# Norms inside the blocks of routings, local attention and quantised network; weights split beside the scoring; constant stack lines of one batch

## The chip, the cores and the metric

One Trainium2 chip, one core. The kernel is written by hand in engine queues: each engine (TensorE = PE, VectorE = DVE, ScalarE = ACT, GpSimd = POOL, SyncE = SP) runs its own list of instructions in order and waits on semaphores. The metric is the time of one execution on the device in microseconds (us), the median of several runs.

## What is computed

Four layers on x (8 batches, 256 tokens, 128 channels) with a context of 8 x 1601 keys. Inputs have layer-wise weights; all in float32.

```python
x = x + L0_xcond(layernorm(x), ctx, ctx, tau, delta, ...)   # attention, 16 heads of 8
x = x + L0_ffn(layernorm(x), w1, w2)                        # BitLinear, 128 -> 512 -> 128
x = x + L1_xcond(layernorm(x), ctx, ctx, tau, delta, ...)
x = x + L1_ffn(layernorm(x), gate, w1, w2, w3)              # 8 experts, top 2
x = x + L2_xcond(ctx, layernorm(x), lenS2, pt, W_a, W_c)    # local window attention
x = x + L2_ffn(layernorm(x), gate, gate_up, down)           # 8 experts, softmax, top 2
x = x + L3_xcond(layernorm(x), ctx, ctx, tau, delta, ...)
x = x + L3_ffn(layernorm(x), norm_scale, router, up, down)  # rms norm, 8 experts, adds its input
```
with
```python
scores = einsum('bhqd,bhkd->bhqk', q, k) * tau[:, :, None, None] + delta[:, None, None, :]
p = softmax(scores / sqrt(8));  y = (p @ v) @ Wo.T + bo
quant_act(x) = clip(round(x * s), -128, 127) / s,  s = 127 / clip(max|x|, 1e-5)
quant_weight(w) = clip(round(w / m), -1, 1) * m,  m = clip(mean|w|, 1e-5)
routing: top_k(xn @ gate.T, 2), softmax of the two (L2: softmax of all eight first)
local: score masked outside pt +- 16, softmax, times exp(-(idx - pt)^2 / 128), tanh(cat @ Wc.T)
```

## The kernel before

The program is a row of blocks: setup, attention 0, norm L0f, quantised network, attention 1, norm L1f, routing 1, experts 1, norm L2a, local attention, norm L2f, routing 2, experts 2, attention 3, norm L3f, routing 3, experts 3, finish. A block is a function that opens its own buffers and semaphores, gives each engine a list, and ends with a barrier of all engines and `clear`, in which SP resets each of its semaphores (L263 to L267). Nothing of a block, its loads too, is issued before the block ahead has ended. `x_sb` (16 tiles of 128 tokens) and `xnT` (the normalised x, transposed) stay in SBUF over all blocks.

**Setup** (L213 to L258) loads x, delta (8 x 1601, one row a batch), the identity and tau. It also fills a tensor in DRAM, `key_stacks`, of 8 batches x 16 heads x 32 lines x 1601. A head's 32 lines are 24 lines of its keys (three parts of 8: high, low, high), a line with the high part of delta, one with its low part, and six of ones. SP issues, in this order, four loads, nine transfers of bq stacks (L235), three of zero rows (L239), six of ones from 128 SBUF rows (L241), and the two delta lines (L244), each read from 8 SBUF rows and repeated over the 16 heads. DVE computes delta_high and delta_low first (L253, L255).

**Attention** runs 32 steps (batch x group of 4 heads), in units of 13 chunks of keys. Only attention 0 makes its own first keys; the others find them written by the attention before. At its start, SP loads wk, bk, ctxT (context of a batch, transposed, L513), wq, bq, wv, wo, bv, bo; PE forms the keys (L666); ACT adds the bias, POOL casts to `khigh` and takes `klow`; SP writes the three key parts to `key_stacks` (L518, 16 heads x 8 x 1601 each), and reads back a stack of 4 heads into each of four buffers `kst` (L526, 128 x 1601), which waits for the writes (`stack_out`) and for all constant lines (`rows_out`). In front of the softmax stands a guard: a bound on the largest score. For the first step PE computes 16 guards (L715, two products each) of a group, DVE reduces each (L576), and a join (L585) must follow before the first scores. Between these guards PE also makes the first values from ctxT, in four pieces (V0 to V3; L669, 4, 4, 4 and 1 tiles), behind guards 3, 6, 9 and 12. With V3, SP issues ctxT of batch 1, waits for klow of batch 1, writes its keys, and reloads kst.

**Norm** (`class Norm`, L320 to L384) takes the mean and variance on DVE with squares and roots on ACT, transposes on PE, and copies to xnT on DVE (L353) and ACT (L372). It is a class with parts for each engine. The attentions call the parts inside their block; `norm` (L388 on) wraps them in a block of their own for the five others.

**Quantised network**: ACT takes |xn| (L1061) and, of both weights, |w| with its sum (L1064); DVE reduces to amax (L1095), scales, rounds (L1099 to L1101), PE transposes xq (L1159), then sums the weight totals over partitions (L1162); DVE quantises the weights (L1104 to L1115), ACT copies the transposed xq (L1066), and the first product (L1169) needs both.

**Routing**: SP loads the gate, `number` (0 to 7 in each row) and the first `early` experts' weights. ACT makes `x_high` (L1317), DVE `x_low` (L1258), PE the scores (L1333, 32 matmul records), DVE finds the top two and their shares (L1260 to L1302), ACT does one Exp in the middle of it (L1320 or L1322) and behind that splits the weights of the early experts (L1384), for which POOL takes the low parts (L1388). `early` is 1, 8, 4 for layers 1, 2, 3.

**Local attention**: SP issues seven loads (L1697 to L1703), all on one semaphore `w_in`; DVE computes from them the rows to gather (`place`, L1736 to L1742), POOL gathers 16 windows of 128 context rows (L1711); DVE goes on to gauss and the mask (L1743 to L1759), and then PE turns windows (L1874) and DVE masks them (L1780).

## Time and profile before

| | before |
|---|---|
| median of 3 runs | 2960.18 us |
| runs | 2958.18, 2960.18, 2979.05 us |
| the profiled execution | 2945.23 us |
| its span in the profile | 2943.4 us |
| PE, DVE, ACT, POOL busy | 87%, 76%, 67%, 23% |
| mean DMA rate | 63 GB/s |

The profile is that of one execution, all of whose instructions have a start and an end. "Idle before" is how long an engine stood still ahead of an instruction, and the name behind `<-` is what ended it. An SP row is the issue of a transfer, not its landing; `x4` joins rows that follow each other, and the time is then their sum. `PEq` stands for the sequencer behind a barrier. PEclk is the granted clock of PE, 1.00 for 2.4 GHz.

### The profile page before, as it was taken

The numbers are of one execution on the slowest core, as the hardware profiler recorded it, in microseconds if no ns is written. First come the engines' busy times: TensorE is split into PE (matmuls) and PEld (weight loads), VectorE is DVE, ScalarE is ACT, GpSimd is POOL, SyncE is SP. The second block draws the span as 40 slices with busy tenths as digits, with TensorE's granted clock in tenths as the row PEclk, the third lists the DMA queues.
The fourth block names the chain that finished last, engine by engine and source line by source line (L and its number), as shares of the span: only waits on it lengthen the run. The fifth ranks groups of instructions, "written<-read, shape, count | busy, mean of one in ns | idle before, by whom it ended". The sixth has DMA issues, their size and how long they took to land. (4 is left out here: it accounts for less than half of the span.)

```text
span 2943.4 us, 59425 instructions
## 1 busy us (share of the span) xinstructions
PE 2568.5 (87%) x22335; PEld 1438.4 (49%) x22338; DVE 2237.4 (76%) x3236; ACT 1985.2 (67%) x4003; POOL 671.2 (23%) x621
## 2 busy tenths in 40 slices
PE   1799999998389999999869996568899999998498
PEld 0344444443244444544447775445454444443376
DVE  2688888885778888888568776467788888885687
ACT  1488888886458888888646554335588888886355
POOL 1322222220142222222023111233422222210222
PEclk9799999998569999999869998879799999997599
DMA  5322222221022222222110000000222222220100
GB/s 126 123 91 88 76 79 86 91 91 35 14 103 91 81 77 81 91 91 91 35 62 25 1 1 6 14 23 17 104 91 84 86 81 77 81 80 2 44 1 15
DMA packets 43342, 186.51 MB, mean 63 GB/s; under 512 B 7292, under 2 KB 14204, under 8 KB 43060
## 3 DMA queue, kind: packets, MB, share of 16 engines
q1 hardware_dynamic: 42548, 181.70, 18.8%
q8 instruction: 177, 2.90, 0.4%
q0 software_dynamic: 512, 1.05, 0.1%
q14 instruction: 105, 0.86, 0.1%
HBM read 116.11 MB, written 66.63 MB: 62 GB/s over the span
## 5 line engine op out<-in xcount | busy, mean ns | idle before, releaser
L576 DVE TENSOR_REDUCE L_partmax<-L_guard 128x2 f32<-128x804 f32 x1536 | 1471.7, 994 | 252.2 <-PE L_guard L715 229.0
L866 ACT ACTIVATE L_probs<-L_score 128x512 f32<-128x512 f32 (+1 forms) x2688 | 1365.2, 566 | 298.3 <-PE L_score L730 286.8
L748 PE MATMUL L_o_ps<-L_probs,L_vx 128*32 128x256 f32 (+1 forms) x9984 | 815.1, 399 | 3.2 <-issue 3.1
L730 PE MATMUL L_score<-L_qs,L_kst 32*128 32x256 f32 (+1 forms) x4992 | 748.5, 335 | 3.0 <-ACT L_probs L866 2.6
L715 PE MATMUL L_guard<-L_kst,L_qg 32*128 32x402 f32 x3072 | 693.9, 454 | 44.7 <-DMA L_kst<-key_stacks 17.8
L730 PEld LDWEIGHTS L_score<-L_qs,L_kst 32*128 32x128 f32 (+1 forms) x4992 | 464.7, 182 | 459.3 <-ACT L_probs L866 211.8
L715 PEld LDWEIGHTS L_guard<-L_kst,L_qg 32*128 32x128 f32 x3072 | 288.6, 186 | 180.0 <-issue 103.3
L748 PEld LDWEIGHTS L_o_ps<-L_probs,L_vx 128*32 128x32 f32 (+1 forms) x9984 | 199.8, 109 | 202.7 <-issue 94.8
L1536 ACT ACTIVATE e_gated<-e_g_ps 128x512 f32<-128x512 f32 x224 | 134.2, 599 | 198.8 <-PE e_g_ps L1448 197.9
L925 POOL CAST L_tqh<-L_tq 128x256 fp32r<-128x256 f32 x96 | 38.1, 397 | 995.4 <-ACT L_tq L844 995.0
L1603 DVE TENSOR_TENSOR e_hid<-e_gated,e_l_ps 128x512 f32<-128x512 f32 x224 | 154.0, 687 | 107.4 <-PE e_l_ps L1448 95.9
L1589 DVE TENSOR_TENSOR e_hid_low<-e_hid,e_hid_high 128x512 fp32r<-128x512 f32 x224 | 220.7, 985 | 14.0 <-ACT e_hid_high L1522 13.6
L1562 POOL TENSOR_TENSOR e_xc_low<-e_xc,e_xc_high 128x512 fp32r<-128x512 f32 x96 | 126.2, 1315 | 353.7 <-ACT e_xc_high L1516 353.0
L912 POOL TENSOR_TENSOR L_vx<-L_vc,L_bv 128x416 f32<-128x416 f32 x96 | 101.5, 1068 | 275.4 <-PE L_o_ps L748 164.7
L666 PE MATMUL L_score<-L_ctxT,L_wk 128*128 128x512 f32 x192 | 97.3, 594 | 60.1 <-DMA L_ctxT<-in_ctxT 60.1
L1522 ACT ACTIVATE e_hid_high<-e_hid 128x512 fp32r<-128x512 f32 x224 | 139.5, 623 | 13.1 <-DVE e_hid L1603 13.1
L1388 POOL TENSOR_TENSOR e_w_low<-e_w_stage,e_w_high 128x1536 fp32r<-128x1536 f32 (+2 forms) x24 | 50.7, 2112 | 287.5 <-ACT e_w_high L1384 286.7
L669 PE MATMUL L_score<-L_wv,L_ctxT 128*128 128x128 f32 (+1 forms) x624 | 102.8, 308 | 0.0
L1446 PE MATMUL e_y_ps<-e_hid_high,e_w_high 128*128 128x512 f32 x224 | 97.8, 436 | 5.3 <-DVE e_hid_low L1589 5.1
L669 PEld LDWEIGHTS L_score<-L_wv,L_ctxT 128*128 128x128 f32 (+1 forms) x624 | 82.0, 203 | 29.6 <-issue 21.4
L1446 PE MATMUL e_l_ps<-e_xc_high,e_w_high 128*128 128x512 f32 x224 | 91.6, 409 | 3.1 <-POOL e_xc_low L1562 3.0
L824 ACT ACTIVATE L_kfull<-L_score,L_bk 128x512 f32<-128x512 f32 x96 | 57.7, 602 | 54.3 <-PE L_score L666 54.0
(311 smaller groups left out, 2801.1 us busy)
## 6 DMA issues: line engine op xcount, KB each, us to landing
L_kst<-key_stacks SPq DMA_DIRECT2D x96, 800.5 KB, 4.4
key_stacks<-L_khigh SPq DMA_DIRECT2D x48, 800.5 KB, 6.9
L_ctxT<-in_ctxT SPq DMA_DIRECT2D x26, 800.5 KB, 4.5
key_stacks<-L_klow SPq DMA_DIRECT2D x24, 800.5 KB, 7.6
e_w_stage<-in_L_experts SPq DMA_DIRECT2D x8, 768.0 KB, 4.3
key_stacks<-ones_line SPq DMA_DIRECT2D x6, 800.5 KB
e_w_stage<-in_L_experts SPq DMA_DIRECT2D x8, 384.0 KB, 4.6
e_w_stage<-in_L_experts SPq DMA_DIRECT2D x8, 192.0 KB, 4.5
```

Source lines behind the costliest of these rows:

```text
L576: nc.vector.tensor_reduce(partmax[:, q, 2 * half:2 * half + 2, run], bank(n)[:, :].rearrange("p (a w) -> p a w", a=2)[:, :, 0:RUN], axis=A ...
L669: last = nc.tensor.matmul(ps[0:chunk_rows(chunk), i * P:(i + 1) * P], ctxT[:, keys(chunk)], wv[:, :], start=True, stop=True)
L715: last = nc.tensor.matmul(ps[:, 512 * a:512 * a + RUN], qg[s % 2][rows, q * P:(q + 1) * P], kst[g][rows, RUNS[run]:RUNS[run] + RUN], start ...
L730: done = nc.tensor.matmul(ps[0:chunk_rows(c), (c - 2 * i) * S:(c - 2 * i + 1) * S], kst[s % G][rows, keys(c)], qs[s % 2][rows, :], start=T ...
L748: last = nc.tensor.matmul(o_ps[32 * j:32 * j + 32, 0:S], vx[0:rows, g * J + j, c, :], probs[place][0:rows, c % 2, :], start=c == 0, stop=c ...
L866: nc.scalar.activation(probs[unit % PROBS][0:rows, :, :].rearrange("p c q -> p (c q)")[:, 0:wide], score_ps[n % SBANKS][0:rows, 0:wide], A ...
L1446: nc.tensor.matmul(out, w[0], x[0], start=start, stop=False)
L1522: nc.scalar.activation(hid_high[v % BUFS][:, :], hid[v % 2][:, :], ACT.Copy).then_inc(hid_high_ready, 1)
L1536: nc.scalar.activation(gated[v % 2][:, :], g_ps[v % 2][:, :], ACT.Silu).then_inc(silu_done, 1)
L1562: nc.gpsimd.tensor_tensor(xc_low[e % BUFS][:, :], xc[e % 2][:, :], xc_high[e % BUFS][:, :].bitcast(F32), ALU.subtract).then_inc(xc_low_rea ...
L1589: nc.vector.tensor_tensor(hid_low[v % BUFS][:, :], hid[v % 2][:, :], hid_high[v % BUFS][:, :].bitcast(F32), ALU.subtract).then_inc(hid_low ...
L1603: nc.vector.tensor_tensor(hid[v % 2][:, :], gated[v % 2][:, :], l_ps[v % 2][:, :], ALU.mult).then_inc(hid_ready, 1)
```

## The change

1. The five norms outside the attentions lose their blocks. `Norm` is made inside the block of routing 1, 2, 3, of local attention and of the quantised network, and its parts stand ahead of each engine's list. Routing loads are issued ahead of the norm. Nine semaphores of the norm move with it.
2. Quantised network: no |xn| on ACT; DVE's reduction takes the absolute value itself; PE does the weight totals ahead of the transposes.
3. Routing: ACT splits the early weights right behind x_high, ahead of the wait for the scores; layer 1 has two early experts.
4. Local attention: three of the loads get a semaphore of their own and go first, place is computed ahead of the norm; gauss and the mask follow the norm.
5. Attention: the first values come a tile at a time, one behind each of guards 0 to 12.
6. Setup: constant lines for batch 0 alone; the other seven batches are written by SP in attention 0 behind ctxT of batch 1 (`later_rows`). The bq transfers go to ACT's queue. The first key write is split: 4 heads, then 12; kst0 waits for the first alone.

```diff
+            sp.wait_ge(stepped, 2)
+            for r in range(3 * DK + 2, 32):
+                sp.dma_start(stack[0, :, r, :], ones[0:H, :]).then_inc(m["first_rows_out"], 16)
+            sp.wait_ge(summed, 2)
+            for r, half in ((3 * DK, high), (3 * DK + 1, low)):
+                sp.dma_start(stack[0:1, :, r, :], half[0:1, None, :].bitcast(F32).to_broadcast([1, H, L])).then_inc(m["first_rows_out"], 16)
...
-            for r in range(3 * DK + 2, 32):
-                sp.dma_start(stack[:, :, r, :], ones[:, :]).then_inc(m["rows_out"], 16)
-            sp.wait_ge(summed, 2)
-            for r, half in ((3 * DK, high), (3 * DK + 1, low)):
-                sp.dma_start(stack[:, :, r, :], half[:, None, :].bitcast(F32).to_broadcast([B, H, L])).then_inc(m["rows_out"], 16)
...
+def later_rows(sp, m, stack, ones, high, low):
+    for r, half in ((3 * DK, high), (3 * DK + 1, low)):
+        sp.dma_start(stack[1:B, :, r, :], half[1:B, None, :].bitcast(F32).to_broadcast([B - 1, H, L])).then_inc(m["rows_out"], 16)
+    for r in range(3 * DK + 2, 32):
+        sp.dma_start(stack[1:B, :, r, :], ones[0:(B - 1) * H, :]).then_inc(m["rows_out"], 16)
...
             def write_stacks(b):
                 sp.wait_ge(klow_ready, split(b))
+                if b == 0:
+                    for part, half in enumerate((khigh, klow, khigh)):
+                        sp.dma_start(stack[0, 0:J, part * DK:(part + 1) * DK, :], half[0:ROWS, :].bitcast(F32)).then_inc(first_out, 16)
+                rest = J if b == 0 else 0
...
             def fill_stack(b, g):
-                if split(b):
+                if split(b) and b == g == 0:
+                    sp.wait_ge(first_out, 48)
+                elif split(b):
                     sp.wait_ge(stack_out, 48 * split(b))
-                sp.wait_ge(m["rows_out"], ROWS_OUT)
+                if b == 0:
+                    sp.wait_ge(m["first_rows_out"], ROWS_OUT)
+                else:
+                    sp.wait_ge(m["rows_out"], ROWS_OUT)
...
             for k in range(GUARDS):
                 guard(0, k)
-                if k in FIRST_VALUES:
-                    keys_or_values(FIRST_VALUES[k], 0, SCORE_RING[-1, FIRST_VALUES[k]])
+                if k < KC:
+                    first_value(k)
...
-            dve.wait_ge(absolute, 1)
-            done(nc.vector.tensor_reduce(amax[:, :], sc3, axis=AX.X, op=ALU.max))
+            parts.vector(dve)
+            done(nc.vector.tensor_reduce(amax[:, :], xn3, axis=AX.X, op=ALU.max, apply_absolute_value=True))
...
+            parts.scalar(act)
+            parts.scalar_takes(act)
+            act.wait_ge(parts.by_scalar, 2)
+            act.wait_ge(parts.by_vector, 2)
             nc.scalar.activation(x_high[:, :], m["xnT"][:, :], ACT.Copy).then_inc(x_high_ready, 1)
+            for e in range(early):
+                split_high(e, 0, w_in, w_high_ready)
             act.wait_ge(stepped, steps_to_raise)
...
-            for e in range(early):
-                split_high(e, 0, w_in, w_high_ready)
...
-            dve.wait_ge(w_in, 16 * N_IN)
+            dve.wait_ge(place_in, 16 * 3)
...
             nc.vector.tensor_tensor(place[:, :, :], keyno[:, :, :], offset[:, :, :], ALU.add).then_inc(placed, 1)
+            parts.vector(dve)
+            dve.wait_ge(w_in, 16 * N_IN)
```

SP's queue from setup to the second batch, before (the numbers of lines are those of each kernel's own file):

```order
L235 DMA L_bq_stacks<-in_L_bq_rows 4x32 x9
L239 DMA L_bq_stacks<-zero_rows 4x8x4 x3
L241 DMA key_stacks<-ones_line 128x1601 x6
L244 DMA key_stacks<-delta_high 128x1x1601
L244 DMA key_stacks<-delta_low 128x1x1601
...
L518 DMA key_stacks<-L_khigh 16x8x1601
L518 DMA key_stacks<-L_klow 16x8x1601
L518 DMA key_stacks<-L_khigh 16x8x1601
L526 DMA L_kst<-key_stacks 128x1601 x4
```

and in the changed kernel:

```order
L230 DMA key_stacks<-ones_line 16x1601 x6
L233 DMA key_stacks<-delta_high 16x1x1601
L233 DMA key_stacks<-delta_low 16x1x1601
...
L497 DMA key_stacks<-L_khigh 4x8x1601
...
L500 DMA key_stacks<-L_khigh 12x8x1601
...
L513 DMA L_kst<-key_stacks 128x1601 x4
...
L491 DMA L_ctxT<-in_ctxT 128x1601
L268 DMA key_stacks<-delta_high 112x1x1601
L268 DMA key_stacks<-delta_low 112x1x1601
L270 DMA key_stacks<-ones_line 112x1601 x6
L500 DMA key_stacks<-L_khigh 16x8x1601
```

The constant lines shrink from 128 rows to 16 in setup, and the 112 others stand between ctxT and the key writes of batch 1.

PE's queue in the first attention, guards (`L0_guard<-L0_kst0`, in two banks in turn, four of them ahead of the first values and three between each two pieces) and first values (`L0_score<-L0_wv`), before:

```order
L715 MATMUL L0_guard0<-L0_kst0,L0_qg0 128x402 x2
L715 MATMUL L0_guard1<-L0_kst0,L0_qg0 128x402 x2
...
L669 MATMUL L0_score0<-L0_wv,L0_ctxT 128x128 x4
L715 MATMUL L0_guard0<-L0_kst0,L0_qg0 128x402 x2
...
L669 MATMUL L0_score1<-L0_wv,L0_ctxT 128x128 x4
```

and now (tiles 0 to 3 fill score0, the next four score1):

```order
L715 MATMUL L0_guard0<-L0_kst0,L0_qg0 128x402 x2
L668 MATMUL L0_score0<-L0_wv,L0_ctxT 128x128
L715 MATMUL L0_guard1<-L0_kst0,L0_qg0 128x402 x2
...
L668 MATMUL L0_score1<-L0_wv,L0_ctxT 128x128
L715 MATMUL L0_guard1<-L0_kst0,L0_qg0 128x402 x2
```

A tile of values now stands behind each guard, instead of four tiles behind each third one.

ACT's queue at routing 3, from the copy of the last xnT to the shares, before:

```order
L1317 ACTIVATE e_x_high<-xnT 128x2048
L1322 ACT_TABLE_LOAD
L1322 ACTIVATE r_small<-r_small 128x16
L1384 ACTIVATE e_w_high<-e_w_stage 128x768 x4
L1327 ACTIVATE e_shares<-r_t_ps 16x512 x2
```

and now:

```order
L1323 ACTIVATE e_x_high<-xnT 128x2048
L1393 ACTIVATE e_w_high<-e_w_stage 128x768 x4
L1330 ACT_TABLE_LOAD
L1330 ACTIVATE r_small<-r_small 128x16
L1333 ACTIVATE e_shares<-r_t_ps 16x512 x2
```

The splits went ahead of the Exp (`r_small`), which needs the top two and so the scores.

## Rows read from the trace of the kernel before

**Rows 1.** The list of PE's waits: engine, line, for what; us, times, longest
```profile
PE L_score L666 <- DMA L_ctxT<-in_ctxT: 60.1, 1, 60.1
...
PE L_guard L715 <- DMA L_kst<-key_stacks: 17.8, 1, 17.8
...
PE r_s_ps L1333 <- DMA r_number<-in_numbers: 14.7, 3, 5.0
```

**Rows 2.** Timeline: start, us, engine, line, operation, count, idle before, releaser; the start
```profile
9.56 1.82 DVE L255 TENSOR_TENSOR delta_low<-delta,delta_high 8x1601 fp32r<-8x1601 f32 x1
...
22.04 1.49 DVE L320 TENSOR_REDUCE L_norm_stat<-x_sb 128x10 f32<-128x1280 f32 x1 [10.50 <-PEq L263]
...
71.81 0.61 SPq L518 DMA_DIRECT2D key_stacks<-L_khigh  x1
...
81.80 2.14 SPq L526 DMA_DIRECT2D L_kst<-key_stacks  x4
...
86.53 0.71 PE L715 MATMUL L_guard<-L_kst,L_qg 32*128 32x402 f32 x4 [17.82 <-DMA L_kst<-key_stacks]
```

**Rows 3.** Windows: stretch, us, busy of PE, PEld, DVE, ACT, POOL, PEclk, DMA share, GB/s
```profile
12.00:24.00 12.00, 0.00 (x0) 0.00 (x0) 1.90 (x2) 1.28 (x1) 1.95 (x2) 1.00 0.92 375
...
32.00:56.00 24.00, 0.00 (x0) 0.00 (x0) 1.48 (x4) 0.00 (x0) 0.00 (x0) 1.00 0.51 58
```

**Rows 4.** Timeline: the guard ladder of the first attention
```profile
89.29 0.70 PE L715 MATMUL L_guard<-L_kst,L_qg 32*128 32x402 f32 x2 [0.20 <-DVE L_partmax L576]
...
89.92 2.07 PE L669 MATMUL L_score<-L_wv,L_ctxT 128*128 128x128 f32 x8
...
92.67 2.80 DVE L576 TENSOR_REDUCE L_partmax<-L_guard 128x2 f32<-128x804 f32 x3 [1.63 <-PE L_guard L715]
...
107.42 0.19 DVE L585 TENSOR_REDUCE nm<-L_partmax 128x8 f32<-128x32 f32 x1
```

**Rows 5.** Timeline: from the norm into the quantised network
```profile
741.78 0.96 DVE L335 TENSOR_TENSOR q_xn<-q_xn,L0f_stat 128x768 f32<-128x768 f32 x1
...
746.02 2.29 DVE L1095 TENSOR_REDUCE q_amax<-q_scratch 128x16 f32<-128x2048 f32 x1 [1.51 <-ACT q_scratch L1061]
...
756.25 0.16 DVE L1104 TENSOR_SCALAR q_ws<-q_y_ps 128x2 f32<-128x2 f32 x1 [2.38 <-PE q_y_ps L1162]
...
760.30 0.63 PE L1169 MATMUL q_h_ps<-q_wq,q_xqT 128*128 128x512 bf16 x1 [4.17 <-DVE q_ws L1115]
```

**Rows 6.** Timeline of routing 1; duration (ns min/median/max) of two lines of all routings; routing 2
```profile
1483.83 0.34 SPq L1236 DMA_DIRECT2D r_gate<-in_L_gateT  x1
...
1487.00 7.00 PE L1333 MATMUL r_s_ps<-r_gate,xnT 128*128 128x8 f32 x32 [4.93 <-DMA r_number<-in_numbers]
...
L1298 DVE TENSOR_TENSOR r_share<-r_share,r_small x3: 291/1841/3545, 1499.8 to 2761.1; 128x128 f32<-128x128 f32 x3
...
L1282 DVE TENSOR_TENSOR r_small<-r_small x1: 847/847/847, 1939.2 to 1939.2; 128x16 f32<-128x16 f32 x1
```

**Rows 7.** Timeline, DVE: norm L2a, local attention and the norm behind it
```profile
1812.50 1.49 DVE L320 TENSOR_REDUCE L2a_stat<-x_sb 128x10 f32<-128x1280 f32 x1 [1.69 <-PEq L263]
...
1827.18 0.06 DVE L1734 MEMSET w_floor<- 128x1 f32 x1 [1.09 <-PEq L263]
...
1834.93 0.17 DVE L1743 TENSOR_TENSOR w_gauss<-w_keyno,w_centre 128x16 f32<-128x16 f32 x1
...
1846.82 0.42 DVE L1780 TENSOR_TENSOR w_keysT<-w_dve_ps,w_valid 128x256 f32<-128x256 f32 x1 [2.10 <-PE w_dve_ps L1874]
...
1904.99 1.49 DVE L320 TENSOR_REDUCE L2f_stat<-x_sb 128x10 f32<-128x1280 f32 x1 [2.60 <-PEq L263]
```

**Rows 8.** Timeline: keys and guards of the second batch
```profile
134.41 0.53 SPq L518 DMA_DIRECT2D key_stacks<-L_khigh  x1
...
162.79 3.71 DVE L576 TENSOR_REDUCE L_partmax<-L_guard 128x2 f32<-128x804 f32 x4 [0.15 <-PE L_guard L715]
```

More of the change, by code:

```diff
@@ L129, in rings @@
     score, guard = {}, {}
-    for name in (*first_keys, *FIRST_QUERIES, *FIRST_VALUES.values()):
+    for name in (*first_keys, *FIRST_QUERIES, *FIRST_VALUES):
         score[-1, name] = len(score)
@@ L193, in build @@
         rows = top.enter_context(ExitStack())
-        setup(nc, t, m, stack, sem, sb, rows)
+        fixed = setup(nc, t, m, stack, sem, sb, rows)
         for layer in (0, 1):
-            attention(nc, t, m, stack, layer, {0: 1, 1: 3}[layer])
+            attention(nc, t, m, stack, layer, {0: 1, 1: 3}[layer], fixed)
             if layer == 0:
@@ L385, in tensor, with attention @@
             last.then_inc(self.turned, 1)
-def norm(nc, t, m, tag, rms, xn=None):
-    with ExitStack() as ctx:
-        sems = []
-        def sb(name, shape, dt=F32):
-            return ctx.enter_context(nc.sbuf_tensor(f"{tag}_{name}", shape, dt))
-        def sem(name):
-            sems.append(ctx.enter_context(nc.semaphore(f"{tag}_{name}")))
-            return sems[-1]
-        banks = [ctx.enter_context(nc.psum_tensor(f"{tag}_ps{i}", [P, 4 * P], F32))[:, :] for i in range(4)]
-        parts = Norm(nc, t, m, tag, rms, xn, sb, sem, banks)
-        ctx.callback(clear, nc, sems)
-        block = ctx.enter_context(nc.Block())
-        @block.sync
-        def _(sp):
-            parts.sync(sp)
-        @block.vector
-        def _(dve):
-            parts.vector(dve)
-        @block.scalar
-        def _(act):
-            parts.scalar(act)
-            parts.scalar_takes(act)
-        @block.tensor
-        def _(pe):
-            parts.tensor(pe)
-def attention(nc, t, m, stack, layer, following):
+def attention(nc, t, m, stack, layer, following, fixed):
     tag = f"L{layer}"
@@ L656, in keys_or_values @@
                 c = int(name[1])
-                if c == 0 and (name[0] == "K" or not own_keys):
+                if name == "K0":
                     pe.wait_ge(ctx_in, 16 * b + 16)
@@ L875, in _ @@
                 take_queries(int(name[1]), SCORE_RING[-1, name])
-            for name in FIRST_VALUES.values():
+            for name in FIRST_VALUES:
                 take_values(int(name[1]), 0, SCORE_RING[-1, name])
@@ L984, in quantised_ffn @@
     N_W = HID * D
-    outer = ExitStack()
-    with outer:
-        xn = outer.enter_context(nc.sbuf_tensor("q_xn", [P, TOK], F32))
-        norm(nc, t, m, "L0f", False, xn)
-        ctx = outer
+    with ExitStack() as ctx:
         def sb(name, shape, dt=F32):
@@ L1140, in _, with gelu, take_turned @@
             tiles(dve, ((0, quantise), (ADD_LAG, add)))
+        @block.scalar
+        def _(act):
+            parts.scalar(act)
+            act.wait_ge(w_in, 32)
+            for i in range(2):
+                nc.scalar.activation(h[i][:, :], w[:, i, :], ACT.Abs, accum_out=wsum[:, i:i + 1]).then_inc(summed, 1)
+            act.wait_ge(turned_x, 1)
+            nc.scalar.activation(xqT[:, :], xT_ps[:, :], ACT.Copy).then_inc(xqT_ready, 1)
+            act.wait_ge(stepped, FINAL_STEP)
+            def gelu(n, i):
+                act.wait_ge(h_ready, n + 1)
+                if later(n, 2):
+                    act.wait_ge(hstep, HSTEPS * (n - 1))
+                nc.scalar.activation(h[i % 2][:, :], h_ps[i % 2][:, :], ACT.Gelu, scale=hscale[:, bass.ds(n, 1)]).then_inc(gelu_done, 1)
+            def take_turned(n, i):
+                act.wait_ge(turned, n + 1)
+                nc.scalar.activation(hqT[i % 2][:, :], t_ps[i % 2][:, 0:HID], ACT.Copy).then_inc(hqT_ready, 1)
+            tiles(act, ((0, gelu), (TURN_LAG, take_turned)))
         @block.gpsimd
@@ L1156, in _ @@
         def _(pe):
+            pe.wait_ge(stepped, 2)
+            pe.wait_ge(summed, 2)
+            nc.tensor.matmul(y_ps[0][:, 0:2], ones[:, :], wsum[:, :], start=True, stop=True).then_inc(totals, 1)
             pe.wait_ge(stepped, 9)
@@ L1160, in _ @@
             last.then_inc(turned_x, 1)
-            pe.wait_ge(summed, 2)
-            nc.tensor.matmul(y_ps[0][:, 0:2], ones[:, :], wsum[:, :], start=True, stop=True).then_inc(totals, 1)
             pe.wait_ge(stepped, FINAL_STEP)
@@ L1230, in route @@
         softmax_first = layer == 2
+        parts = Norm(nc, t, m, f"{tag}n", layer == 3, None, lambda n, *shape: sb(f"norm_{n}", *shape), lambda n: sem(f"norm_{n}"),
+                     [bank[:, :] for bank in t_ps])
         ctx.callback(clear, nc, sems)
```

81 lines of the change are left out of this document (45 added, 36 removed).

## The prediction, written before the changed kernel ran

> **What bounds the kernel now.** I read the page first: one core, four layers in series. Each stage ends in a barrier and pays its fill again. In the steady attention stages PE, ACT and DVE overlap, and nothing of the change is in there; so I looked for the stage starts. The list of PE's waits names them [rows 1]: 60.1 us until the first ctxT lands, 17.8 us until the first key stack is back, and 14.7 us in three waits for the routing's r_number. Then the timeline of the start [rows 2] and the windows over it [rows 3]. The reader is to see that the next block starts at 22.04 and then everything stands still: from 32 to 56 us the DMA share is 0.51 and only 58 GB/s move, against 0.92 and 375 GB/s at 12 to 24, when the lines of ones were written from 128 rows. So it is the two delta lines, read from 8 rows of SBUF, that keep the ring busy, with ctxT behind them. After them comes K: stack write at 71.81, reload at 81.80, first guard at 86.53. Last I read the guard ladder [rows 4], the quantised start [rows 5], the routings [rows 6], the local start [rows 7] and the second batch's deadline [rows 8].
>
> **Setup and the first attention.** The delta lines now have 32 destination rows (205 KB) in place of 256 (1.64 MB); ones go from 4.9 to 0.6 MB. The 12 bq transfers go to ACT, idle until the first norm, and are hidden: uncovered they would cost some 8 us. What gates SP is then DVE's delta_low, done at 9.56 + 1.82 = 11.38 [rows 2]; two narrow issues (0.5 each) and 1.1 us of block end follow, so the next block starts near 13.5 (22.04 now). How long do 205 KB from a single row take? At the 58 GB/s of the eight rows [rows 3], 3.5 us; if one row gives an eighth of it, 7.25 GB/s, 28 us. I take 9, the geometric middle, as no row lies nearer. So they land near 21.5, ctxT's 0.8 MB behind them at 375 GB/s with some 2 us of latency near 25: 60.1 − 25.0 = −35.1.
> The Trainium skill's SBUF page (section on door 1, the DMA port swizzle) lets four neighbouring partitions share one port of about 27 GB/s. Eight rows on two ports would give 54 GB/s, which agrees with 58 here; one row alone would give 27 GB/s, or 7.6 us, an estimate from that page that would make the term −36.5.
>
> **The first stack write** is split in 4 and 12 heads, with kst0 waiting for the 4 alone. Now from the write to the guard it is 86.53 − 71.81 = 14.7 us [rows 2], of which 10.0 are the three writes of 0.8 MB. If the 4 heads go over all engines at 375 GB/s, 0.6 MB are out in 1.6 us rather than 6.6, less what three more issues cost on SP: −3.4 in all. If a transfer with 4 outer rows runs on 4 of 16 engines (375/16 = 23.4 GB/s each), it takes 6.5 us, and the 12 heads' three issues (kst's four took 2.14 together [rows 2], these may take 1 to 2 each) and packets stand between it and the reload: +3.9. The row at 32 to 56 speaks for the second: a source of 8 rows held 0.51 of the engines [rows 3]. I take +3.5. First guard: −35.1 + 3.5 = **−31.6**.
> The Trainium skill's page DMA: Bandwidth & Descriptors (section on why a DMA increments its semaphore by 16, and how many engines) takes the largest count up to 16 that divides the slowest dimensions of both sides: 8 for the delta lines, as the share of 0.51 shows, 4 for these writes. Here the rule speaks against an edit of this change.
>
> **The later lines.** SP issues eight transfers of 112 rows at about 69 us, behind ctxT of batch 1. They carry what was taken from setup: 1.43 MB of delta from seven rows (58 GB/s × 7/8: 28 us), 4.3 MB of ones (375 GB/s: 11.5 us), so done near 111. The K write of batch 1 is queued behind them; it is issued at 134.41 now [rows 8], so it could go near 100, but lands near 117, and the reload near 122. The guards of batch 1 begin at 162.79 now [rows 8], in the new kernel near 162.8 − 34.2 = 128.6. Some 6 us of slack: cost 0, hidden by batch 0's attention. Without that cover it would be the whole 40 us.
>
> **The ladder** (three attentions). Four guards, then four value tiles in one piece: a guard's pair takes 89.92 − 89.29 = 0.63, four tiles 2.07, and DVE, at 2.80/3 = 0.93 a guard, waits 1.63 each time [rows 4]. The whole goes from 86.53 to 107.42 = 20.9. Interleaved, a step is 0.63 + 0.52 = 1.15 on PE, above DVE's 0.93: 13 × 1.15 + 3 × 0.93 + 0.5 = 18.3, so −2.6 each, **−7.8** for three. From above it is 0, from below DVE's bound, 16 × 0.93 + 0.71 + 1 = 16.6: −4.3 each. These durations are the rows' own, so the clock stays as it was in them.
>
> **Quantised network.** The norm ends at 741.78 + 0.96 = 742.74; the max starts at 746.02, after a barrier and ACT's Abs [rows 5]. Now it follows at once: −3.3. xq ends at 756.25 − 2.38 = 753.87 and becomes 750.6. Before, DVE then waits 2.38 for the weight total; now the totals are early, so its weight steps (756.25 up to the 760.30 less 0.4) run at 750.6 to 754.2 beside the transposes, and ACT's copy of them ends at 754.5. First product near 755.1 against 760.30 [rows 5]: −5.2. The memset and the identity cast now stand ahead of the norm: +0.4.
>
> **Routings.** PE's three waits for r_number are 14.7 us [rows 1]: barrier, issue and landing (issued at 1483.83, scoring at 1487.00 [rows 6]). Some 0.7 of each is DVE's last copy of xnT, which stays: 12.6 remain. All of it goes, as the loads have the norm's 13 us to land: −4.2 each. POOL's weight splits then no longer fall on DVE's later steps: one and the same operation takes 0.29 undisturbed, 3.54 in layer 1 (so −3.25) and 1.84 in layer 3, where four in a row are hit: 1.53 × 4 = −6.1; in layer 2 it is operations such as the 0.85 for a size that takes 0.17, in all some 3.0 [rows 6, 7]. The splits now start 2 us into the scoring, and where POOL is not done when DVE takes the scores it meets DVE's search for the top two, which is long enough to cover it in layers 1 and 3; layer 2's eight reach 3 to 4 us into a softmax that comes ahead of the search, so I count 2.2 there. Bound from above: the collisions come back at their full price on the next DVE steps, 0. The second weight of layer 1 split early spares 0.8 in the experts. Sum: 1: −8.1, 2: −6.3, 3: −10.3.
>
> **Local attention.** Gauss starts at 1834.93 [rows 7]. Now norm and local start in one block: place's three loads (the routing's two took 3.17 [rows 6], a third some 0.4 more) and seven steps of 0.2 come first and hold the norm back by 5.0; the norm takes 1827.18 − 1.09 − 1812.50 = 13.6, so gauss comes at 1831.2: −3.7. Gathers run beside the norm, so the 2.10 that DVE waits at 1846.82 goes but for some 0.4: −1.7. Together **−5.4**.
>
> **What it costs.** Nine semaphores more in five blocks. The gap ahead of the next block's first operation is 2.60 where 28 are cleared and 1.09 where 9 are [rows 7]: 0.08 each, +0.5 a block (+0.6 in local): q −4.8 + 0.5 = −4.3, routings −7.6, −5.8, −9.8, local −4.8.
>
> **Sum.** −31.6 − 7.8 − 4.3 − 7.6 − 5.8 − 9.8 − 4.8 = −71.7. Against its own execution: 2945.2 − 71.7 = 2873.5. That execution is 15.0 under the median of the runs, so the forecast is 2960.2 − 71.7 = **2888**.
>
> **Rivals.**
> (a) One source row gives only an eighth of eight rows: ctxT 19 to 24 us later, 2912. For it: the 58 GB/s alone. Against: nothing shows that the rows, not what they share, set it. 0.13.
> (b) The 4-head write uses all engines: −3.4 in place of +3.5 and a faster reload, 2880. Against it the share of 0.51. 0.12.
> (c) The later lines end 10 to 20 us after 111 (their writes compete with values, ctxT and K), and batch 1 stalls by 5 to 14: near 2900. 0.06.
> (d) The change does nothing to speak of: the start's wait was not from the lines, and routing collisions only move: above 2931. 0.03.
> (e) Slower: the seven-row delta transfer is confined to one engine. At 58/8 = 7.25 GB/s its 1.43 MB take 197 us, so it lands near 266 + 11 for the ones, and batch 1, due at 128.6, stalls some 150: 2888 + 150 = 3038. It decides once the lines land later than about 190. Against it: the eight-row form used half the engines [rows 3]. 0.04.
>
> **The numbers.** My forecast has 0.62. The range runs from 2874 (b, with a ladder at its lower bound) to 2912 (a); outside lie d, e and the tails of a, 0.2. A measurement of this kernel tells about 1%, 30 us, from no change; faster than 2931 hold my forecast, a, b and c, 0.93; within 1% d, 0.03; slower e, 0.04.
>
> **What would show it.** PE's wait for ctxT near 25, first guard near 55; 18.3 us from there to the join in each attention; the eight later lines done before 120, no wait for L_kst in batch 1; no wait for r_number; the share step (1.84 and 3.54 now) back at 0.29; first product of the quantised network 12.4 after the end of its norm in place of 17.6. The prediction is wrong if ctxT comes after 40, if batch 1's guards wait for a reload, or if the share steps stay long.

## The result and the profile after

| | before | changed |
|---|---|---|
| median | 2964.26 us | 2913.55 us (2909.17 to 2918.01) |
| ratio | | 0.9833, 95% interval 0.9805 to 0.9861 |
| profiled execution, span | 2943.4 us | 2911.7 us |
| mean granted clock of it | 0.912 | 0.900 |

The change is faster by 1.7%, 50.7 us between medians, and not by the 71.7 forecast; 2913.55 lies 1.6 us above the range. Between the two profiled executions it is 31.7 us only. That these two differences disagree by 19 us is part of the result, and the first experiment is on it. The median of the kernel before has one run more than the one that the forecast started from (2960.18); from that one the gain is 46.6 us.

The list of PE's waits (engine, line, for what; us, times, longest), answering to [rows 1]:

```profile
PE L_score L655 <- DMA L_ctxT<-in_ctxT: 23.9, 1, 23.9
...
PE L_guard L715 <- DMA L_kst<-key_stacks: 22.4, 2, 20.6
```

ctxT comes at 23.9 in place of 60.1, and no wait for r_number is left in the list. A second wait for L_kst has appeared.

Two lines of the list of transfers (out and in, count, KB, us from issue to landing), and one window of DMA while the 4-head write runs, ahead of the other 12 heads (stretch, us, busy of PE, PEld, DVE, ACT and POOL, PEclk, DMA share, GB/s):

```profile
key_stacks<-delta_high SPq DMA_DIRECT2D x1, 100.1 KB, 6.1
...
key_stacks<-delta_low SPq DMA_DIRECT2D x1, 100.1 KB, 8.7
```

```profile
36.00:38.00 2.00, 0.00 (x0) 0.00 (x0) 0.00 (x0) 0.00 (x0) 1.76 (x3) 0.50 0.24 80
```

The two delta lines of batch 0, read from one row of SBUF, were issued at 12.21 and 12.88 and had landed at 18.3 and 21.6, 9.4 us in all. The 4-head write keeps 0.24 of the 16 engines busy, about four.

The timeline of the start and the ladder (start, us, engine, line, operation, count, idle before), answering to [rows 2, 4]:

```profile
10.37 1.81 DVE L256 TENSOR_TENSOR delta_low<-delta,delta_high 8x1601 fp32r<-8x1601 f32 x1
...
14.58 1.49 DVE L332 TENSOR_REDUCE L_norm_stat<-x_sb 128x10 f32<-128x1280 f32 x1 [2.23 <-PEq L275]
...
34.55 0.72 SPq L497 DMA_DIRECT2D key_stacks<-L_khigh  x1
...
42.72 7.97 SPq L513 DMA_DIRECT2D L_kst<-key_stacks  x4
...
51.75 0.70 PE L715 MATMUL L_guard<-L_kst,L_qg 32*128 32x402 f32 x2 [20.60 <-DMA L_kst<-key_stacks]
...
52.38 0.79 PE L668 MATMUL L_score<-L_wv,L_ctxT 128*128 128x128 f32 x2
...
53.10 0.70 PE L715 MATMUL L_guard<-L_kst,L_qg 32*128 32x402 f32 x2
...
53.84 1.00 DVE L565 TENSOR_REDUCE L_partmax<-L_guard 128x2 f32<-128x804 f32 x1 [0.29 <-PE L_guard L715]
...
72.81 0.19 DVE L574 TENSOR_REDUCE nm<-L_partmax 128x8 f32<-128x32 f32 x1
```

The first guard stands at 51.75 in place of 86.53. From the issue of the first key write to it pass 17.2 us, 14.7 before: the 4-head writes free the reload after 8.2 us in place of 10.0, but the first stack, kst0, then takes 8.8 us to land (42.72 to 51.51) in place of 4.5. From a guard's start it is 0.63 to a value tile, and from there 0.72 to the next guard: 1.35 a step, and DVE still waits 0.29 to 0.36 for each guard. The join comes at 72.81, 21.06 after the first guard; it was 20.89.

SP's queue with the later lines, in the same columns, and the windows over it (stretch, us, busy of PE, PEld, DVE, ACT and POOL, PEclk, DMA share, GB/s):

```profile
69.70 0.83 SPq L268 DMA_DIRECT2D key_stacks<-delta_high  x1
...
71.40 34.09 SPq L270 DMA_DIRECT2D key_stacks<-ones_line  x6
...
105.54 3.74 SPq L500 DMA_DIRECT2D key_stacks<-L_khigh  x1
...
130.88 0.83 SPq L513 DMA_DIRECT2D L_kst<-key_stacks  x2
```

```profile
77.00:105.00 28.00, 28.00 (x254) 13.45 (x252) 20.73 (x24) 21.37 (x43) 8.49 (x7) 0.85 0.63 149
...
110.00:120.00 10.00, 10.00 (x115) 5.02 (x114) 8.58 (x11) 7.49 (x16) 1.00 (x2) 1.00 0.79 249
...
120.00:130.00 10.00, 9.95 (x112) 5.63 (x110) 8.64 (x12) 9.26 (x19) 1.85 (x3) 1.00 0.13 50
```

The six lines of ones take SP 34 us to issue, 4.0 to 8.7 each, where a line of ones takes 0.5 to 1.3 in setup; the key write of batch 1, whose low part is ready at 100.8, goes out at 105.54, and is back only at 130.88, after 10 us in which 0.13 of the engines, about two of 16, move 50 GB/s.

What the late reload does to PE, in the same columns: first the changed kernel around its wait, then the whole step from join 3 to join 4 (joins are the instructions that end a guard set, one a step, numbered 0 to 95), and then the same step in the kernel before.

```profile
130.00:136.00 6.00, 4.15 (x46) 1.92 (x42) 3.33 (x6) 3.56 (x8) 2.27 (x3) 1.00 0.67 238
...
133.00:161.00 28.00, 26.15 (x197) 10.71 (x197) 16.57 (x21) 15.85 (x31) 5.15 (x6) 0.63 0.29 112
```

```profile
166.50:185.00 18.50, 18.45 (x198) 8.72 (x197) 16.20 (x21) 15.55 (x32) 5.18 (x6) 1.00 0.27 90
```

PE waits only 1.85 us for the reload. But right behind it, from 136.4 to 156.9, the granted clock is 0.50, where the kernel before has 1.00 throughout; so the same step keeps PE busy for 26.15 us in place of 18.45. Of the 9.5 us that this "stall" costs, 7.7 are work at the lower clock and 1.85 are waiting.

The quantised network, the first routing and the local attention, answering to [rows 5 to 7]; in the row of L1300, the former L1298, the durations are ns, least, median and most:

```profile
727.99 0.96 DVE L347 TENSOR_TENSOR q_xn<-q_xn,q_norm_stat 128x768 f32<-128x768 f32 x1
...
728.98 2.29 DVE L1068 TENSOR_REDUCE q_amax<-q_xn 128x16 f32<-128x2048 f32 x1
...
740.83 1.01 PE L1165 MATMUL q_h_ps<-q_wq,q_xqT 128*128 128x512 bf16 x2 [2.06 <-ACT q_xqT L1122]
```

```profile
1465.48 6.97 PE L1342 MATMUL r_s_ps<-r_gate,xnT 128*128 128x8 f32 x32 [0.87 <-DVE xnT L365]
...
L1300 DVE TENSOR_TENSOR r_share<-r_share,r_small x3: 291/292/292, 1478.2 to 2733.6; 128x128 f32<-128x128 f32 x3
```

```profile
1786.53 0.06 DVE L1746 MEMSET w_floor<- 128x1 f32 x1 [1.67 <-PEq L275]
...
1789.92 0.17 DVE L1748 TENSOR_SCALAR w_first<-w_centre 128x8 f32<-128x8 f32 x1 [3.33 <-DMA w_batch<-in_numbers]
...
1804.79 0.17 DVE L1757 TENSOR_TENSOR w_gauss<-w_keyno,w_centre 128x16 f32<-128x16 f32 x1
```

The max follows the norm at once, the first product comes 11.9 us after the norm's end (17.6 before, 12.4 forecast), the scoring waits 0.87 us, for DVE's copy of xnT and no longer for r_number, the share step takes 0.29 in all three routings, and gauss comes 18.3 after the block's first DVE instruction (22.4 before).

Measured by stage between like instructions of the two profiles (joins as numbered above):

```
stage                                           before   changed  difference  forecast
start to first guard                             86.53     51.75     -34.8      -31.6
three ladders                                    62.41     62.75      +0.3       -7.8
joins 1 to 4 of attention 0 (second batch)       55.99     65.47      +9.5        0
quantised network, with its norm and end         73.02     68.49      -4.5       -4.3
routing 1 and experts 1, with norm              343.28    334.78      -8.5       -7.6
local attention, with norm                       92.49     88.76      -3.7       -4.8
routing 2, with norm, to the experts             47.61     42.34      -5.3       -5.8
routing 3, with norm, to the experts             61.40     52.50      -8.9       -9.8
ends of the attentions, joins 64-95, experts 2  807.02    831.04     +24.0        0
```

The last line holds join 30 to 31 and from there to the norm (+3.8, +6.6), join 63 to the norm (+1.1), joins 64 to 95 and from there to the norm (+5.9, +0.5), and the experts of layer 2 (+6.1). Nothing of the change is in them.

### The profile page after: what moved, and what is told of

The parts are those of the page before. It is cut to its first block and busy times, and to the rows that moved or that the text cites. A ratio compares the mean times of both kernels' runs of the same rounds, so it can differ in the third digit from the quotient of the medians.

```text
span 2911.7 us, 59323 instructions
## 1 busy us (share of the span) xinstructions
PE 2614.1 (90%) x22338; PEld 1455.8 (50%) x22338; DVE 2228.7 (77%) x3236; ACT 1981.7 (68%) x4002; POOL 674.4 (23%) x621
## 5 line engine op out<-in xcount | busy, mean ns | idle before, releaser
L748 PE MATMUL L_o_ps<-L_probs,L_vx 128*32 128x256 f32 (+1 forms) x9984 | 829.4, 406 | 3.1 <-issue 3.1
L715 PE MATMUL L_guard<-L_kst,L_qg 32*128 32x402 f32 x3072 | 708.8, 460 | 35.4 <-DMA L_kst<-key_stacks 22.4
L715 PEld LDWEIGHTS L_guard<-L_kst,L_qg 32*128 32x128 f32 x3072 | 294.8, 188 | 172.2 <-issue 116.9
L1598 DVE TENSOR_TENSOR e_hid_low<-e_hid,e_hid_high 128x512 fp32r<-128x512 f32 x224 | 217.6, 971 | 13.8 <-ACT e_hid_high L1531 13.4
L655 PE MATMUL L_score<-L_ctxT,L_wk 128*128 128x512 f32 x192 | 98.3, 599 | 23.9 <-DMA L_ctxT<-in_ctxT 23.9
L834 ACT ACTIVATE L_vc<-L_score 128x512 f32<-128x512 f32 x72 | 43.9, 610 | 80.5 <-PE L_score L668 68.4
L590 DVE RECIPROCAL L_rcp<-L_guard 128x8 f32<-128x8 f32 x96 | 20.0, 208 | 101.1 <-PE L_guard L695 101.1
L1455 PE MATMUL e_g_ps<-e_x_high,e_w_high 128*128 128x512 f32 x224 | 92.9, 415 | 0.0
```

The source lines that it names most:

```text
L715: last = nc.tensor.matmul(ps[:, 512 * a:512 * a + RUN], qg[s % 2][rows, q * P:(q + 1) * P], kst[g][rows, RUNS[run]:RUNS[run] + RUN], start ...
L748: last = nc.tensor.matmul(o_ps[32 * j:32 * j + 32, 0:S], vx[0:rows, g * J + j, c, :], probs[place][0:rows, c % 2, :], start=c == 0, stop=c ...
L1455: nc.tensor.matmul(out, w[0], x[0], start=start, stop=False)
L1598: nc.vector.tensor_tensor(hid_low[v % BUFS][:, :], hid[v % 2][:, :], hid_high[v % BUFS][:, :].bitcast(F32), ALU.subtract).then_inc(hid_low ...
```

## The experiments

Twelve experiments ran, two of them the two kernels themselves once more. "Changed" stands for the changed kernel. An edit is shown by its main lines; "..." marks what is left out. The runs of the kernel before that stood beside them had medians of 2958.2, 2959.1 and 2960.8 us, one for each group of four.

**1. The kernel before once more**, no edit.

> The kernel before once more, for a second profile. Its first profiled execution took 2945.2 us against a median of 2964 and the changed kernel's 2913.5, so 20 us of the forecast gain of 71.7 are open between profile and medians. Theory A (TensorE's clock at the end of the attentions falls at a place that varies from execution to execution of either kernel): this profile shows the granted clock low for 15 us or more longer at some attention end or in the experts of layer 2 than the first one did, and a span of 2955 to 2970. Theory B (the changed kernel itself makes the clock fall earlier): the clock falls at 709, 1449 and 2693 us again, within 3 us, and the span is 2943 to 2948.

One execution: 2966.11 us, with a mean clock of 0.903. Two windows of the first profile of the kernel before, joins 30 to 31 and joins 91 to 95, and then joins 91 to 95 of this one:

```profile
681.00:699.00 18.00, 17.42 (x200) 8.50 (x196) 16.66 (x22) 14.82 (x31) 0.00 (x0) 1.00 0.01 2
...
2607.00:2682.00 75.00, 72.59 (x794) 34.70 (x792) 66.38 (x87) 60.29 (x123) 10.36 (x13) 0.95 0.07 23
```

```profile
2617.00:2703.00 86.00, 83.62 (x770) 37.60 (x766) 65.25 (x84) 58.40 (x118) 8.58 (x12) 0.74 0.06 20
```

The same instructions, joins 91 to 95, take 74.4 us at a clock of 0.95 and 87.7 at 0.74; experts 2 take 99.5 and 104.1. These stretches and the attentions' ends hold 20.2 of the 20.9 us between the two spans of one kernel. So theory A holds for the last attention and experts 2: where TensorE's clock falls from 2.4 to 1.2 GHz (1.00 to 0.50 in the rows) is not fixed by the program there. At the ends of the first two attentions it fell at the same place in both profiles, at 708 and 1445 us. Over the runs beside the experiments, the kernel before went from 2947.9 us at a mean clock of 0.911 to 2974.7 at 0.898, 2 us for each 0.001. The execution that I summed against, 2945.2, was faster than all of these.

**2. The changed kernel once more**, no edit.

> The changed kernel once more, for the spread of its clock. The runs of the kernel before lie between a mean granted clock of 0.899 with 2972 us and 0.911 with 2948, about 2 us for each 0.001. Theory (the stall of the second batch and the longer ladder cost the changed kernel clock as well): six more runs lie at 0.897 to 0.903 and 2905 to 2920. Rival (chance of the first four runs): the clock spreads up to 0.910 as in the kernel before, with 2895 there.

2912.18 us, 2909.59 to 2914.13, at 0.900 to 0.903; ratio 0.9834 (0.9808 to 0.9861). With the first four, nine runs lie at 0.898 to 0.903, and none reached what the kernel before often has, 0.905 to 0.911. So a part of the clock loss belongs to the changed kernel. In its profile, the window of joins 30 to 31, which answers to the row 681 to 699 above:

```profile
657.00:679.00 22.00, 21.44 (x194) 9.36 (x195) 17.27 (x23) 14.81 (x30) 0.00 (x0) 0.69 0.01 2
```

Here the clock falls, at 665.5, while PE is busy 97% of the stretch and has not paused for more than 0.32 us in the 20 us before, and it did so in the second profile too (21.38 and 21.40 us for that step, 17.54 before). Between the means, 0.901 and 0.906, lie some 10 us by the 2 us for each 0.001.

Part of this is the stall at the second batch. In all seven profiles with the later lines as they are in the changed kernel and a wait for the reload (1.2 to 3.3 us), the clock is at 0.50 for 10 to 27 us right behind that wait; in before, before_again, old_setup, before_wide, wide and best, which have no such wait, it stays at 1.00 there. The 20.5 us of the changed kernel alone are 0.0035 of its mean clock, 7 of the 10 us. The early fall at the end of attention 0 is another matter, and what moves it is not settled: it is there in wide and best (31 us ahead of join 31), which have no stall, and not in whole, pairs and splits_late, which have it (8 to 9 us behind join 31). Median clocks do not follow the stall alone either: without it 0.908 (experiment 3), 0.910 (5) and 0.912 (12), with it 0.900 to 0.905, but 0.912 in pairs (8), and single runs of pieces (9) have both 0.898 to 0.901 and 0.905 to 0.910.

**3. Delta from 128 rows** (wide).

```diff
-            sp.dma_start(delta[:, :], t["fside_BxS2_0"])
+            sp.dma_start(delta[:, :], t["fside_BxS2_0"][:, None, :].to_broadcast([B, H, L]))
...
-        sp.dma_start(stack[1:B, :, r, :], half[1:B, None, :].bitcast(F32).to_broadcast([B - 1, H, L]))
+        sp.dma_start(stack[1:B, :, r, :], half[H:P, :].bitcast(F32))
```

> The changed kernel, with delta loaded into 128 SBUF rows (one for each batch and head) and its high and low part computed there, so that the delta lines are written from 16 and from 112 rows like the lines of ones, in place of one and seven rows. Theory source rows (the seven rows that hold the delta lines set the 50 us of the later lines): eight later transfers are out in about 20 us, SP's wait ahead of the key write of batch 1 is for klow again, join 3 to join 4 of attention 0 takes 18.6 us in place of 28.1, and the gain is 9.5 us and more, 2903 or less. Rival (the lines of ones hold the queue, since they are issued 34 us long): still 28 us, 2913.

2896.31 us (2891.93 to 2914.54), ratio 0.9794 (0.9766 to 0.9821). SP's queue and the window over the eight later lines:

```profile
71.02 0.43 SPq L268 DMA_DIRECT2D key_stacks<-delta_high  x1
...
71.96 10.46 SPq L270 DMA_DIRECT2D key_stacks<-ones_line  x6
...
102.20 0.61 SPq L500 DMA_DIRECT2D key_stacks<-L_khigh  x1
...
113.73 5.17 SPq L513 DMA_DIRECT2D L_kst<-key_stacks  x2
```

```profile
72.00:84.00 12.00, 9.56 (x44) 4.67 (x44) 9.04 (x12) 4.99 (x10) 7.63 (x5) 0.50 0.96 337
```

The six issues of ones take 10.5 us in place of 34, although they are the same transfers; 0.96 of the engines move 337 GB/s. The key write waits for klow again, its reload is issued 11.5 us later instead of 25.3, and join 3 to 4 takes 18.60 us (28.12 changed, 18.62 before), at a clock of 1.00. The seven source rows were the cause. The wider load has its price at the start: ctxT comes 0.7 us later, the first guard at 53.06 for 51.75.

**4. The later lines in two parts** (later_split): lines of batch 1 where all were, those of batches 2 to 7 behind the reload of kst0.

```diff
+                later_rows(sp, m, stack, *fixed, 1, 2)
             for b in range(B - 1):
                 write_stacks(b + 1)
                 fill_stack(b + 1, 0)
+                if own_keys and b == 0:
+                    later_rows(sp, m, stack, *fixed, 2, B)
```

> The changed kernel, with the later constant lines in two parts: those of batch 1 behind its ctxT, those of batches 2 to 7 behind the key write and first reload of batch 1. Theory stall (the 112-row lines block SP's queue for 34 us and the rings until the keys of batch 1 are out): the step from join 3 to join 4 of attention 0 falls from 28.1 back to 18.6 us, SP's wait ahead of the key write is again for klow, and the kernel gains 9 to 10 us, about 2904. Rival (the stall has another cause, the split of the first write or the late reload alone): it stays at 28 us and 2913.

Slower than the changed kernel: 2935.32 us, ratio 0.9918 (0.9890 to 0.9947). Both halves of the expectation are answered by SP's queue:

```profile
115.01 40.78 SPq L270 DMA_DIRECT2D key_stacks<-ones_line  x6
...
155.90 4.31 SPq L515 DMA_DIRECT2D L_kst<-key_stacks  x1
...
161.67 30.39 SPq L515 DMA_DIRECT2D L_kst<-key_stacks  x2
```

The key write goes out in time (101.47), kst0 is reloaded at 112.94. But now kst1 stands behind the block of lines, which keeps SP for 41 us, and the steps from join 2 to 3 and 3 to 4 take 28.4 and 45.4 us. The gain that I expected did not come; the theory that it is enough to clear the way for the first key write was wrong. The later lines need 40 us and more of the queue wherever they stand; I had put them where less slack was.

**5. Setup and lines as before, the rest changed** (old_setup).

> The changed kernel with setup, the constant lines and the first key write as before, and so all of the change but its last part. Theory A: the norms, the routings and the local attention bring 7.3 + 5.7 + 10 + 4 + 5 us less 3 for the block ends: 25 to 32 us under the kernel before, 2932 to 2939 and without the stall at the second batch. Theory B (the clock is lost by the changed kernel's stage starts, which keep TensorE idle for less time): under 15 us, 2949 or more.

2927.37 us, ratio 0.9896 (0.9869 to 0.9922): 31 us under its neighbours of the kernel before, so the norms, routings, local attention and quantised network bring what the stage table says; join 3 to 4 takes 18.61. The changed kernel is 48.6 us under its neighbours (experiment 2), so the last part of the change is worth 18, of the 34.8 that it wins at the start.

**6. The kernel before with delta from 128 rows, nothing else** (before_wide): the edit of 3, all batches in setup.

> The kernel before with one edit: delta is loaded into 128 SBUF rows, and the two delta lines are written from 128 rows. All constant lines of all batches stay in setup. Theory (the eight source rows, not the 6.5 MB, held ctxT back): all lines are out at about 32 us, PE's wait for ctxT falls from 60.1 to 34 us, and 26 us of the changed kernel's 34.6 are had with this edit alone, so 2933. Rival (the amount of the lines matters as much): ctxT after 45 us, 2945 or more.

2931.28 us, ratio 0.9907 (0.9873 to 0.9942), from PE's waits and SP's queue:

```profile
PE L_score L666 <- DMA L_ctxT<-in_ctxT: 35.1, 1, 35.1
...
18.06 1.19 SPq L244 DMA_DIRECT2D key_stacks<-delta_high  x1
...
22.99 1.17 SPq L513 DMA_DIRECT2D L_ctxT<-in_ctxT  x1
```

ctxT at 35.1: 25 of the 36 us come from where the lines are read, with all 6.5 MB still in setup. The other 11, from fewer lines and from the bq transfers on ACT's queue, no run takes apart.

**7. The first key write in one piece** (whole).

> The changed kernel with the first key write in one piece of 16 heads for each part, as before. It took 14.7 us from the issue of the write to the first guard before, and takes 17.2 in 4 and 12 heads. Theory (the 4-head write runs on 4 engines and the 12-head issues stand ahead of the reload): 14.7 again, so 2.5 us less. Rival (the split helps and something else delays the first guard): 17.2 or more.

2904.81 us, ratio 0.9802 (0.9766 to 0.9838).

```profile
35.55 0.57 SPq L496 DMA_DIRECT2D key_stacks<-L_khigh  x1
...
45.49 0.81 SPq L507 DMA_DIRECT2D L_kst<-key_stacks  x2
```

The write takes 9.9 us to the reload's issue here and 8.2 in the changed kernel, but the four issues of kst take 2.1 in place of 8.0. From the write to the first guard it is 14.6 again, first guard at 50.1. The split costs 2.6 us by place: kst0 is asked for earlier (42.72 for 45.49), but takes 8.8 us to land in place of 4.4, while the 12 heads are still being written. By medians the two kernels can't be told apart: whole's four runs go from 2888.6 to 2912.7.

**8. Value tiles in pairs** (pairs) and **9. in pieces of four** (pieces).

```diff
-                if k < KC:
-                    first_value(k)
+                if k % 2 == 1:
+                    for chunk in range(k - 1, min(k + 1, KC)):
+                        first_value(chunk)
```

> The changed kernel with the first values in pairs of tiles behind every second guard. Theory (a change from guards to value tiles costs 0.2 us, and pieces of four leave DVE idle): first guard to join near 19.8 us in place of 21.1 (single tiles) and 20.9 (pieces of four), 1.2 an attention, 3.6 in all, 2910. Rival (each value tile has its price, whatever stands beside it): 21.1.

> The changed kernel with the first values in pieces of four tiles behind guards 3, 6, 9 and 12, as before; all else as changed. My prediction counted 2.6 us an attention for the interleaving, so 7.8 us more, 2921. Theory now (a single tile between two guards takes 0.72 us to the next start where one in a piece takes 0.50, which gives back what the overlap wins): first guard to join 20.9 in all three attentions, and the same time within 1 us, 2913.

Pieces: 2909.91 us (2892.99 to 2920.74), ratio 0.9830 (0.9790 to 0.9870), not to be told from changed; its ladders take 20.89, 20.89 and 20.64 us. Pairs: 2883.07 us (2881.51 to 2901.71), ratio 0.9757 (0.9722 to 0.9792), ladders of 17.98, 17.99 and 17.72:

```profile
52.04 0.71 PE L715 MATMUL L_guard<-L_kst,L_qg 32*128 32x402 f32 x4 [20.61 <-DMA L_kst<-key_stacks]
...
52.68 1.22 PE L668 MATMUL L_score<-L_wv,L_ctxT 128*128 128x128 f32 x4
...
53.90 0.70 PE L715 MATMUL L_guard<-L_kst,L_qg 32*128 32x402 f32 x2
...
55.43 1.22 PE L668 MATMUL L_score<-L_wv,L_ctxT 128*128 128x128 f32 x4
56.59 0.72 PE L715 MATMUL L_guard<-L_kst,L_qg 32*128 32x402 f32 x4
...
57.33 3.70 DVE L565 TENSOR_REDUCE L_partmax<-L_guard 128x2 f32<-128x804 f32 x4 [0.78 <-PE L_guard L715]
...
70.02 0.19 DVE L574 TENSOR_REDUCE nm<-L_partmax 128x8 f32<-128x32 f32 x1
```

Two tiles take 1.22 us to the next guard at first and 1.16 from then on; one takes 0.72, and four take 2.01 (89.92 to 91.93 in the kernel before), all at a clock of 0.50. All three come out as 0.43 a tile and 0.29 for each turn from guards to values. With one turn for two guards, DVE waits 2.2 us in the whole ladder, where it waits 0.36 at nearly every guard of the changed kernel. I had expected 19.8 us a ladder. The pairs are worth 9.1 us by place; the other 20 of this kernel's gain on the changed one stand in stretches where its profile has the higher clock (0.912 in the mean), in the main the ends of attentions 0 and 3. That the pairs raise the clock is not shown: best, which has them too, is as high, but single runs of the kernel before reach 0.911 without them.

**10. Weight splits behind the Exp** (splits_late).

> The changed kernel with the routings' weight splits behind the Exp again (layer 1 keeps two early experts). Theory collision (GpSimd's low parts lengthen DVE's share steps): from the scores' copy to the last pair step the routings get back 3.2 us in layer 1, 1.6 to 3 in layer 2 and 6.1 in layer 3, with the step that takes 0.29 at 1.8 to 3.5 again, 11 to 12 us in all, 2925. Rival (the removed block ends and number waits account for the gain, the splits do not): under 3 us, 2916.

2920.28 us, ratio 0.9865 (0.9834 to 0.9897). The share step, in ns, least, median and most of the three routings:

```profile
L1300 DVE TENSOR_TENSOR r_share<-r_share,r_small x3: 292/1845/3560, 1469.1 to 2735.1; 128x128 f32<-128x128 f32 x3
```

From the score copy to the last pair step: 13.43, 13.22 and 13.14 us, against 6.99, 11.49 and 7.49. In layer 1 it is even 3.2 more than in the kernel before, as two weights are split now. 6.4 + 1.7 + 5.7 = 13.8 by place; against the neighbours it is 38.8 us faster where the changed kernel is 48.6, so 10 by medians.

**11. The norm ahead of place** (place_late).

```diff
+            parts.vector(dve)
             dve.wait_ge(place_in, 16 * 3)
...
-            parts.vector(dve)
             dve.wait_ge(w_in, 16 * N_IN)
```

> The changed kernel with the norm of the local attention ahead of place again (its loads keep their own semaphore and come first). Theory (what was gained there is the removed block end; the gathers ran far ahead of their use): from the block's first DVE instruction to gauss 15 to 16 us in place of 18.3, since the norm no longer waits for the three loads, but the first rounds wait for gathers; the sum within 2 us of the changed kernel. Rival (place ahead of the norm is worth 2 us and more).

```profile
1791.34 0.06 DVE L1746 MEMSET w_floor<- 128x1 f32 x1 [1.67 <-PEq L275]
...
1806.15 0.17 DVE L1757 TENSOR_TENSOR w_gauss<-w_keyno,w_centre 128x16 f32<-128x16 f32 x1
```

Gauss comes 14.8 us after the block's first instruction, 3.5 earlier than in the changed kernel, and the rest of the block takes 72.8 in place of 70.5 us, waiting for gathers. 87.6 against 88.8 and 87.8 in the changed kernel's two profiles: place ahead of the norm is worth nothing. 2905.71 us, ratio 0.9812 (0.9781 to 0.9843), which the clock (0.899 to 0.906) covers.

**12. 3, 7 and 8 together** (best).

> The changed kernel with delta from 128 rows, the first key write in one piece, and first values in pairs of tiles. If the three gains are separate, they add: 9.5 us for the stall at batch 2's first step, 2.7 for the first write, 3.1 for each of three ladders, less 1.3 for the wider load of delta: 20 us under the changed kernel's 2913.6, so 2893 by places; at a mean granted clock of 0.91, as pairs had it, 2873. Rival (clock): the gains hold only where the clock's low stretches do not grow, and the time is over 2885.

2880.67 us (2874.85 to 2887.10), ratio 0.9732 (0.9703 to 0.9762), at 0.909 to 0.913: faster than both kernels, and 31.5 us under the changed one beside it, between the 2893 that I had counted by places and the 2873 for a higher clock. Ladders of 17.98, 17.98 and 17.73, joins 3 to 4 in 18.60, first guard 26.5 after ctxT.

## Why the prediction was wrong, point by point

- **The start: right.** ctxT at 23.9 for my 25.0, first write +2.5 for my +3.5 (whole), first guard at 51.75 for 54.9. The term for one source row came out at 9.4 us for my 9. That is a value between two bounds eight times apart, not a derivation, so its nearness is in part luck; and the geometric middle of 3.5 and 28 is 9.9, not 9.
- **The later lines: the step that failed first.** I counted 28 us for seven rows and 11.5 for ones, one after the other, and 6 us of slack. The lines and the key write behind them were out at 130.9 and not at 117. That the seven rows caused it is shown by wide; that the lines of ones and the key write had to finish on the few engines still loaded with seven-row lines (0.13 busy from 120 to 130) is how I read it, not shown. The price was of another kind too: I had counted only a wait, and 7.7 of the 9.5 us are work at a granted clock of 0.50 behind a wait of 1.85. Rival (c), to which I gave 0.06, came true: 5 to 13 us over joins 1 to 4 in the seven profiles with these lines (9.5 and 11.5 in the changed kernel's two), none in wide and best. It gave other reasons, the values, ctxT and K as rivals for the engines.
- **The ladder: mis-sized to nothing.** "Interleaved, a step is 0.63 + 0.52 = 1.15": a lone tile takes 0.72, so the step is 1.35, −2.6 became +0.2. The rate of a tile was read inside a run of eight matmuls, which hides what the turn costs. The bound of 0 that I gave was where it came out.
- **Quantised network, routings: right within 1 us** each, with both mechanisms told apart: barrier and number wait −4.05, −3.9, −4.1 (norm to scoring), collisions −3.3, −1.7, −5.7.
- **Local attention: right in size to 1.1, wrong in part.** −4.2 to gauss, but +0.4 behind it where I counted −1.7, and the order of place and norm makes no difference (place_late).
- **The base: a term that I left out.** The sum was made against an execution with a clock of 0.912, and moved to the median as if the clock were the same for both kernels. The changed kernel's runs have 0.901 in the mean where the kernel before has 0.906, some 10 us, of which about 7 are the low stretch behind the stall and so the same microseconds as in the 9.5.
- Together: −71.7, +8.1 for ladders, +9.5 for the stall, −3.2 for the start and +1.4 for the other stages make −55.9. The clock adds 10 by the means, or 3 without what the stall already counts: −46 to −53. Measured are −50.7, beside after_again −48.6, and −46.6 from the forecast's own base.
- The Trainium skill's page SBUF — State Buffer (section on door 1, the DMA port swizzle) stood beside the forecast: the port of four neighbouring partitions, some 27 GB/s, gave an estimate of 54 GB/s for eight rows, where 58 were measured, and of 7.6 us for the one row, where 9.4 passed from the first issue to the second landing. With the source rows spread over 112 partitions (wide) the eight later lines went at 337 GB/s, which fits too. The Trainium skill's page DMA: Bandwidth & Descriptors (section on why a DMA increments its semaphore by 16, how many engines) gives a 4-head write 4 engines; the trace agrees, with 0.24 of 16 busy while it ran alone.

## What to carry to other kernels

Ask of a transfer between SBUF and DRAM how many partitions it reads, not only how many bytes it moves: loading a small operand replicated into 128 rows (an edit of four lines) gave 25 of 36 us at the start, and took the stall out of the later copy. When interleaving two kinds of matmul, price the turn between them, and try two per turn before one. Price a wait of PE with the clock behind it: here 1.85 us of waiting came with 20.5 us at half the clock, and cost 9.5. When a kernel's clock moves, compare stage by stage between like instructions, and make the sum against more than one execution, since the fastest one flatters the kernel before.

## What was not expected of the hardware

- The granted clock falls in the middle of attention stretches in which PE is busy 97% of the time, at places that differ between executions of one program (74.4 or 87.7 us for the same joins 91 to 95). Between the two profiles of the kernel before this is 20.2 of 20.9 us.
- Behind a wait of PE of 1.85 us the granted clock was at 0.50 for 20.5 us, with PE busy again; the step of 18.6 us took 28.1.
- A transfer from few rows slows those that are queued with it: six transfers of ones from 112 rows took 34 us to issue behind the seven-row lines, 10.5 us behind the same lines from 112 rows.
- A single 128x128 float32 value tile between two guards costs 0.72 us, two cost 1.16, four 2.01, at a clock of 0.50: 0.43 a tile and 0.29 a turn.
